# The Gelu table load of ScalarE moved ahead of the turn of the second token tile (8-core gated block)

**Trace summary.** One profiled execution on the slowest core, in us unless ns is written; L12 is line 12 of the kernel. 1 busy time (PEld: TensorE's weight loads), 2 busy tenths in 40 slices (PEclk: granted clock), 3 DMA queues, 4 the chain that ended last, 5 costly groups with the idle time before them and its releaser, 6 DMA issues.

```text
span 78.9 us, 1988 instructions; the slowest of 8 cores (78.5 to 78.9 us)
## 1 busy us (share of the span) xinstructions
PE 68.4 (87%) x547; PEld 55.9 (71%) x551; DVE 59.6 (76%) x278; ACT 46.7 (59%) x85; POOL 32.0 (41%) x45
## 2 busy tenths in 40 slices
PE   1999899899898998986893978999869999999970
PEld 1988688797697884665771635576628979999960
DVE  1463649888779885765899879976799899979640
ACT  0706456798789127366679888856999989000000
POOL 4535400060000021100299999999549924800000
DMA  0739898993000000000000000000000000001001
GB/s 0 221 93 223 242 217 235 310 278 117 7 0 8 0 0 0 0 4 0 0 0 0 8 0 4 4 0 0 0 0 8 0 0 0 0 0 37 0 0 33
DMA packets 5408, 4.05 MB, mean 51 GB/s; under 512 B 277, under 2 KB 5014, under 8 KB 5398
## 3 DMA queue, kind: packets, MB, share of 16 engines
q1 hardware_dynamic: 5110, 3.80, 17.9%
q10 hardware_dynamic: 288, 0.13, 0.6%
HBM read 3.80 MB, written 0.13 MB: 50 GB/s over the span
## 4 chain that ended last, share of the span: by engine, by line
PE 57%; issue 13%; DVE 11%; ACT 8%; POOL 4%; another core or an unknown queue 1%; DVEq 1%; ACTq 0%; POOLq 0%
PE work L701 9%; PE summed L701 7%; PE summed L421 6%; PE ring L685 3%; PE ring L688 3%; PE ring L715 2%; PE summed L715 2%; PE work L730 2%; DVE top L1319 2%; DVE hh L1235 2%; ACT weight L799 1%; ACT mask L999 1%; PE ring L641 1%; DVE xs L1127 1%; PE work L466 1%
## 5 line engine op out<-in xcount | busy, mean ns | idle before, releaser
L378 POOL TENSOR_TENSOR weight<-sim 128x1024 f32<-128x1024 f32 x6 | 11.3, 1910 | 0.0
L799 ACT ACTIVATE weight<-ring 128x1024 f32<-128x1024 f32 x8 | 8.0, 1017 | 1.9 <-PE ring L688 1.8
L1383 DVE SCALAR_TENSOR_TENSOR weight<-ring,theta,weight 128x1024 f32<-128x1024 f32 x6 | 7.6, 1281 | 1.3 <-ACT weight L799 1.2
L701 PEld LDWEIGHTS summed<-ident,weight 128*128 128x128 f32 x64 | 7.3, 141 | 1.5 <-issue 0.6
L394 POOL TENSOR_TENSOR weight<-weight,mask 128x1024 f32<-128x1024 f32 x3 | 7.2, 2403 | 2.6 <-ACT mask L1005 2.6
L701 PE MATMUL summed<-ident,weight 128*128 128x128 f32 x64 | 8.0, 273 | 0.1
L701 PE MATMUL work<-ident,weight 128*128 128x128 f32 x64 | 7.3, 273 | 0.0
L701 PEld LDWEIGHTS work<-ident,weight 128*128 128x128 f32 x64 | 7.1, 141 | 0.0
L421 PE MATMUL summed<-warm_in 128*128 128x128 bf16 x51 | 5.5, 283 | 1.6 <-DVE warm_in L1052 1.6
L329 POOL TENSOR_TENSOR rstd<-var_eps,mhalf 128x1 f32<-128x1 f32 x2 | 1.2, 605 | 13.1 <-DVE var_eps L1100 13.1
L1383 DVE SCALAR_TENSOR_TENSOR weight<-weight,theta 128x512 f32<-128x512 f32 (+1 forms) x7 | 6.5, 972 | 0.0
(11 more groups left out here) (235 smaller groups left out, 174.7 us busy)
## 6 DMA issues: line engine op xcount, KB each, us to landing
wq_in<-in_L_ffn_wq SPq DMA_DIRECT2D x2, 512.0 KB, 9.2
down_in<-in_L_ffn_expert_down SPq DMA_DIRECT2D x1, 512.0 KB, 11.4
up<-in_L_ffn_expert_up SPq DMA_DIRECT2D x1, 512.0 KB, 11.9
ffn_in<-in_L_ffn_w_gate SPq DMA_DIRECT2D x1, 256.0 KB, 5.6
ffn_in<-in_L_ffn_w_up SPq DMA_DIRECT2D x1, 256.0 KB, 5.9
ffn_in<-in_L_ffn_w_down SPq DMA_DIRECT2D x1, 256.0 KB, 6.0
keys_in<-in_L_ffn_keys SPq DMA_DIRECT2D x1, 256.0 KB, 6.2
xin<-in_x SPq DMA_DIRECT2D x1, 128.0 KB, 2.8
```

Of the source, the lines that this page charges most:

```text
L378: tt(weight[:, u, :].rearrange("p (i j) -> p i j", j=NK), half[:, 0, :].unsqueeze(2).broadcast_to([P, NK, NK]), half[:, 1, :].unsqueeze(1) ...
L701: last = mm(sums[t][:, c, :], weight[:, u, c * P:(c + 1) * P], ident[:], start=(at == 0 and c % 4 == 0), stop=(at == HEADS - 1 and c % 4 = ...
L799: cp = lambda o, i: nc.scalar.activation(o, i, ACT.Copy)
L1383: stt(w[:, cols], source[:, cols], theta[:, t, h:h + 1], w[:, cols], ALU.is_ge, ALU.mult).then_inc(selected, 1)
```

**Old kernel.**

| | before |
|---|---|
| time, median of 3 runs | 81.03 us (80.96 to 81.29) |
| the profiled execution's own time | 80.81 us |
| its span on the slowest core | 78.9 us (78.5 to 78.9 over the cores) |
| PE (TensorE) busy | 68.4 us, 87% |
| DVE (VectorE) busy | 59.6 us, 76% |
| ACT (ScalarE) busy | 46.7 us, 59% |
| POOL (GpSimd) busy | 32.0 us, 41% |
| ACT table loads | 4, mean 1283 ns |
| share of the chain of waits that ended last | PE 57%, issue 13%, DVE 11%, ACT 8%, POOL 4% |

**Reference program.**

```python
x = x + jnp.tanh(g_xattn[0]) * _L0_xattn_ref(_layernorm(x), ctx_1024, ctx_1024, WK, WV, WQ)
x = x + jnp.tanh(g_ffn[0]) * _L0_ffn_ref(_layernorm(x), w_gate, w_up, w_down)
x = x + jnp.tanh(g_xattn[1]) * _L1_xattn_ref(_layernorm(x), ctx_1024, Wq, Wkv)      # softmax: Exp
x = x + jnp.tanh(g_ffn[1]) * _L1_ffn_ref(_layernorm(x), norm_w, wq, keys, expert_down, expert_up)

def _L1_ffn_ref(x, norm_w, wq, keys, expert_down, expert_up):   # 8 heads, 32 keys per half, K = 16
    x_norm = x * rsqrt(mean(x * x) + EPS) * norm_w
    sim = einsum('bthpd,hkpd->pbthk', (x_norm @ wq).reshape(B, T, HEADS, 2, DIM_KEY), keys)
    s1, i1 = top_k(sim[0], K); s2, i2 = top_k(sim[1], K)
    final_scores, pk = top_k(s1[..., :, None] + s2[..., None, :], K)   # of the K * K pairs
    hidden = gelu(einsum('btd,bthkd->bthk', x_norm, expert_down[final_idx]))
    return einsum('bthk,bthkd->btd', hidden * relu(final_scores), expert_up[final_idx])
```

**Patch.** The one-column activation that loads the Gelu table stands behind `mid_of(0)` and ahead of `turned_xs(1, 1)` in ScalarE's list, and no longer between `read_split(0)` and `normalised()`. Nothing else is changed; the lists of the other engines are the same.

```diff
             scores_of(0)
             high_of(0)
             mid_of(0)
+            load_table(ACT.Gelu)
             turned_xs(1, 1)
             low_of(0)
             slack_of(0)
             scores_of(1)
             high_of(1)
             read_split(0)
-            load_table(ACT.Gelu)
             normalised()
             mid_of(1)
             read_pairs(2)
```

**Estimate beforehand.** The prediction took the chain of waits from GpSimd's normalised x through TensorE's turn and pair sums to ScalarE's copy as the bound; 0 gained and 0 lost gave 81.05 us, range 80.75 to 81.4.

**After the run.** The edit cost 0.61% of the run time.

| | before | after |
|---|---|---|
| time, median of 20 runs of each | 81.06 us | 81.73 us |
| lowest run | 80.64 us | 80.93 us |
| ratio after / before, 95% interval | | 1.0061 (1.0033 to 1.0089) |
| the profiled execution's own time | 80.81 us | 81.72 us |
| span on the slowest core | 78.9 us | 80.1 us |

The account below looks back on a forecast made before the run.

Parts of the forecast that it names:

- Where the change acts: At the load's old place, 42.25 to 43.65 us: removing it wins ScalarE about 0.3 us of idle time, 0 on the chain.
- The delays: Second tile's scores start 1.1 us later, near 40.3; subtraction ends at 42.75, copy of tile 0's split near 43.4 us.
- The margin of 0.4 us: ScalarE's copy of tile 0's split ends near 43.4 us, 0.4 us ahead of the pair sums that read it.
- TensorE's wait of 1.27 us takes up the whole delay, the sum is 0: TensorE's wait for GpSimd's normalised x, before the turn at 42.90 us, absorbs the 1.1 us delay: 0 gained, 0 lost.
- The strongest way to the other side: Delay of 1.4 to 1.6 us, turn late, pair sums 0.3 to 0.5 us later: 81.5 us; chance of slower 0.16.
- A loss by the delay itself, on all cores: Follow-up rival: table load and scores collide or the queue comes late, 0.3 to 0.5 us on every core; no chance given.
- A loss by the table load as such: Follow-up rival: the load's place among transfers or what it holds up costs; without it, ratio 0.997 to 1.002; no chance given.

**Why the prediction was wrong.**

**The main cause.** The change leaves TensorE standing idle for 1.02 us at 39.3 to 40.3 us, behind two shorter waits of 0.67 and 0.28 us. On two of the eight cores of the profiled execution TensorE's granted clock then halved, from 2.4 to 1.2 GHz, for about 3.4 us (40.1 to 43.5 us on one, 40.2 to 43.6 on the other). There the second tile's scores took 2.05 us for 1.10, the pair sums came 1.2 us later, and the core's span was 80.1 us for 78.9. In 20 executions 31 of 160 cores, these two among them, had the same mean clock, 0.979; where it fell on the other 29 isn't known. The time is that of the slowest of eight cores: 15 of the 20 executions had such a core, and they had a median of 81.91 us, the other five one of 81.03 us. With 14 more warming products (small matmuls whose result nobody reads) in that wait, and nothing else different from the changed kernel, the time was 0.9947 (0.9902 to 0.9991) of the kernel before, though the scores started just as late. The shorter waits have their part: with 9 more such products in the wait of 0.67 us, and the one of 1.02 us kept whole, the time was 0.9981 (0.9943 to 1.0019) of the kernel before.

**Where the change acts: right.** The prediction said that neither ScalarE nor the table bounds the kernel there, and that what is taken away from behind the copy of tile 0's split wins nothing. On a core with the full clock the copy of the normalised x began 0.3 us earlier (43.34 for 43.65 us), and ScalarE only waited longer ahead of the pair sums (0.59 for 0.36 us).

**The delays: right; one margin was misread.** The second tile's scores were to start near 40.3 us (40.28), the subtraction to end at 42.75 (42.77), still ahead of the turn at 42.90 (it began at 42.84), and the copy of the split to end near 43.4 (43.38, from 42.24 + 1.14). The pair sums started at 43.56 us. The margin of 0.4 us ahead of them was counted to a row of the kernel before at 43.84 us that has one product; the unit begins with two, and the trace of before has the loads of their weights (PEld) from 43.57 us:

```profile
43.57 0.15 PEld L685 LDWEIGHTS work<-pick_hm,splitT 128*128 128x128 bf16 x2
```

So the row at 43.84 us is the second product, the first began near 43.6 us (two of them take 0.59 us and one 0.38, so they start 0.21 us apart), and the margin was about 0.2 us (43.38 to 43.56 after the change). It held all the same.

**"TensorE's wait of 1.27 us takes up the whole delay, the sum is 0": the step that failed.** This step had TensorE's wait for GpSimd's normalised x swallow the 1.1 us of delay at no cost. It came out so on the cores that kept the full clock, and it left out that the wait itself moves. The same idle time was taken from behind 3.0 us of unbroken work, where it had cost nothing in the profiled execution, and put among other short waits. The prediction priced a wait by what is late behind it, and not by what it does to the clock of the work that follows. The profile before gave a granted clock of 1.00 in every stretch from 36 us to the end, and the sum had no term for a change of it; measured, that term was 1.2 us on each of the two traced cores that it hit.

That the clock hangs on the work, the Trainium skill says in "TensorE: Matmul & The Clock Gate", Part 1: "the default state is throttled, and activity releases the throttle." This case's traces agree: the clock fell late in a wait on one core and at its end on the other, and came back behind nearly unbroken work (2.96 of 3.00 us busy). The same page, under Terms, prices a throttled stretch at its length times the share of the clock that is lost; by that the 3.4 us at half clock would be an estimated 1.7 us, and the trace shows 1.2 us, at the pair sums and in the span.

**The strongest way to the other side: a near hit for another reason.** It named a delay of 1.4 to 1.6 us that would make the turn and the pair sums late, for 81.5 us. The delay was 1.1 us, as forecast, on both cores that were read, one with the full clock and one without. The turn and the pair sums did come late, on the cores whose clock fell, and the measured time is 81.73 us; that it lies so near the named 81.5 is luck.

**Rivals.** A loss by the delay itself, on all cores, is ruled out by the run in which the wait was filled and the delay kept, where the cores that kept the clock had a median span of 79.0 us for 79.1 in the kernel before on that chip. A loss by the table load as such is ruled out by a kernel with no Gelu table, in which two plain copies of 1.05 and 0.41 us held ScalarE at the same place: 8 of 32 cores had a mean clock under 0.985, for 13 of 200 in the kernel before. Two of the eight were traced; one lost its clock in another stage (12 to 16 us), and the other had its clock down to 0.62 and 0.53 in the two stretches from 40 to 44 us.

**What stays open.** Why one core halves its clock and its neighbour does not, with the same waits to a few hundredths of a microsecond. How many of the 31 low cores lost it at this place, as some low cores occur before the change too (13 of 200 on the second chip). Whether the cores at full clock also lost a little (79.3 us for 79.1 when the changed kernel ran on the second chip). And whether the filled kernel is truly faster than the one before (its interval ends at 0.9991): it has almost no wait left at 41.6 us, where the kernel before has 1.27 us, which would fit with fewer low cores (3 of 80 for 13 of 200 with a mean clock under 0.985), but no run took this apart.

**What to carry to other kernels.**

A wait of TensorE that is off the critical path isn't free to be moved: look at what stands around its new place, and count the short waits beside it. When a change shifts an instruction that TensorE waits for, compare the list of TensorE's waits and the granted clock by stretches on every core, not on one; a fall that hits one core in five reaches an 8-core time in three executions of four. If the order has to stay, a few warming products in the wait, short enough to end before the data come, can take the loss away: here 14 of them, 0.78 us in a wait of 1.02, did.

**What the runs showed of the hardware that was not expected.**

- A wait of 1.02 us, with 0.67 and 0.28 us of waiting in the 2.5 us ahead of it, was followed by the half clock on two of the eight cores of the profiled execution, and 31 of 160 cores in 20 executions had the same mean clock of 0.979. A longer wait, 1.27 us behind 3.0 us of unbroken work, was followed by none on the eight cores of the profiled execution before the change.
- With the wait of 0.67 us mostly filled and that of 1.02 us kept, no core of the profiled execution lost its clock, and the time was 0.9981 (0.9943 to 1.0019) of that before. A mean clock under 0.985 was seen on 4 of 72 cores, for 20 of 72 in the changed kernel on the same chip, each without one execution in which a whole die ran lower than that, at 0.85 to 0.96.
- The mean clock of 0.979 comes mostly on single cores: cores 0 and 4 in one execution, others in the next, with about 1.2 us more than the neighbours. In one of the 20 executions all four cores of a die had it.
